# Where the first router products, the last output projection and the first weight split stand between attention and feed-forward

### What is the reference?

```python
def _L0_cond_ref(x, mask, Wq, Wo):              # x: (16, 256, 512)
    q = jnp.transpose(x, (0, 2, 1)) @ Wq.T
    ...
    attn = jax.nn.softmax(logits, axis=-1)
    ctx = jnp.einsum('bhqk,bhkd->bhqd', attn, qh)
    ctx = ctx.transpose(0, 2, 1, 3).reshape(B, T, D)
    return jnp.transpose(ctx @ Wo.T, (0, 2, 1))

def _L0_ffn_ref(hidden_states, W_router, W_sgate, Ws_gate_up, Ws_down, We_gate_up, We_down):
    x = hidden_states.reshape(-1, 512)          # 4096 tokens
    logits = x @ W_router.T
    probs = jax.nn.softmax(logits, axis=-1)
    rw, sel = jax.lax.top_k(probs, 2)
    ...
    sh = _silu_and_mul(x @ Ws_gate_up, I_SH) @ Ws_down
    shared_out = sh * jax.nn.sigmoid(x @ W_sgate.T)
    ...
    return (shared_out + sparse_out).reshape(orig_shape)

x = x + _L0_ffn_ref(_L0_cond_ref(x, cond_2048, Wq, Wo), ...)
```

### What does the change do?

The router's products move into a function `route(g)`, which writes group g to a bank of its own (the score banks). Groups 0 and 1 are placed after the first and the third of the last eight attention steps, groups 2 and 3 after the last step. In those steps the second pair of output projection products goes to another bank (`T_BANK[0]`), and waits for that bank's readers of the last probabilities, not for the first pair's readers. ScalarE copies the four groups' logits ahead of the high part of the first weights, and VectorE makes the low part after the first `AHEAD` steps of the router's chain. `lgT` moves in SBUF to the place of `lneg`.

```diff
+        L_BANK = bank[0:4]
...
-            def out_projection(b, w):
+            def out_projection(b, w, bank_=M_BANK):
...
+                def route(g):
+                    toks = slice(g * GRP, (g + 1) * GRP)
+                    if g == 0:
+                        pe.wait_ge(l_done, 1 + TILES * BH * (half + 1))
+                    pe.wait_ge(xlo_ok, 1 + DC * (BH * half + 2 * (g + 1)))
+                    for k in range(KT):
+                        o = L_BANK[g][0:RC, :]
...
+                    last.then_inc(lgT_mm, 1)
...
                     if at == 5 and behind:
-                        out_projection(before_b, 3)
+                        out_projection(before_b, 3, M_BANK if main else T_BANK[0])
...
-                    if at == 4 and behind:
+                    if at == 4 and behind and main:
                         pe.wait_ge(xlo_ok, 1 + DC * before_b + 1)
                         out_projection(before_b, 2)
+                    if at == 4 and behind and not main:
+                        pe.wait_ge(ev[1], 1 + 2 * (PG * m + s - at))
+                        pe.wait_ge(ev[0], 2 + 2 * (PG * m + s - at))
+                        out_projection(before_b, 2, T_BANK[0])
...
                 for s in range(PG, PG + GPB):
                     step_of(BPAIRS - 1, s, True, False, main=False)
-
-                pe.wait_ge(xlo_ok, 1 + DC * BH * (half + 1))
-                for g in range(NG):
-                    toks = slice(g * GRP, (g + 1) * GRP)
-                    if g >= 2:
-                        pe.wait_ge(lgT_ok, NG * half + g - 1)
...
+                    if s - PG in (0, 2):
+                        route((s - PG) // 2)
+
+                for g in (2, 3):
+                    route(g)
...
                 for s in range(PG, PG + GPB):
                     step_of(BPAIRS - 1, s, True, False, main=False)
+                    if s - PG in (2, 3):
+                        lgT_out(s - PG - 2)
+                for g in (2, 3):
+                    lgT_out(g)
                 split_gu_high((0, EARLY * half), 0, 2 * IW)
-
-                act.wait_ge(xlo_ok, 1 + DC * BH * (half + 1))
-                for g in range(NG):
-                    act.wait_ge(lgT_mm, NG * half + g + 1)
...
-                split_gu_low(half * NBLK, 0, 2 * IW)
-                dve.wait_ge(xlo_ok, 1 + DC * BH * (half + 1))
                 dve.wait_ge(lg_tr, half + 1)
...
                 assert count[0] == AHEAD
+                split_gu_low(half * NBLK, 0, 2 * IW)
```

More of the change, by code:

```diff
@@ L122, in adaln_ffn @@
             v = [sb(att, f"v{j}", [P, TC, D]) for j in range(2)]
+            with ExitStack() as end:
+                lgT = sb(end, "lgT", [RC, TOK])
             lneg = sb(att, "lneg", [P, RG, T])
@@ L143, in adaln_ffn @@
             with ExitStack() as rtr:
-                lgT = sb(rtr, "lgT", [RC, TOK])
                 lg = sb(rtr, "lg", [P, NT, RC])
@@ L605, in out_projection @@
                 for c in range(DC):
-                    last = nc.tensor.matmul(M_BANK[:, (w % 2) * D:(w % 2 + 1) * D], ctxT[:, c, w * P:(w + 1) * P],
+                    last = nc.tensor.matmul(bank_[:, (w % 2) * D:(w % 2 + 1) * D], ctxT[:, c, w * P:(w + 1) * P],
                                             woT[:, c, :], start=(c == 0), stop=(c == DC - 1))
@@ L642, in _ @@
             for half in range(HALVES):
+                def route(g):
[5 more added lines that the diff above has]
+                        o = L_BANK[g][0:RC, :]
+                        nc.tensor.matmul(o, wr_hi[:, k, :], xt_hi[:, k, toks], start=(k == 0), stop=False)
+                        nc.tensor.matmul(o, wr_hi[:, k, :], xt_lo[:, k, toks], start=False, stop=False)
+                        last = nc.tensor.matmul(o, wr_lo[:, k, :], xt_hi[:, k, toks], start=False, stop=(k == KT - 1))
+                    last.then_inc(lgT_mm, 1)
                 def step_of(i, s, behind, ahead_, main=True):
@@ L906, in sums_out, with x_high @@
                 nc.scalar.activation(rrT[:, :], M_BANK[:, :], ACT.Copy).then_inc(rr_ok, 1)
-            def x_high(b, bi, n):
+            def x_high(b, bi, n, bank_=M_BANK):
                 act.wait_ge(xo_done, 1 + DC * b + n + 1)
                 nc.scalar.activation(xt_hi[:, 2 * n:2 * n + 2, bass.ds(bi * D, D)],
-                                     M_BANK[:, :].rearrange("p (t d) -> p t d", d=D), ACT.Copy).then_inc(xhi_ok, 1)
+                                     bank_[:, :].rearrange("p (t d) -> p t d", d=D), ACT.Copy).then_inc(xhi_ok, 1)
             def split_gu_high(load, j, cols):
@@ L936, in _, with lgT_out @@
             for half in range(HALVES):
+                def lgT_out(g):
+                    act.wait_ge(lgT_mm, NG * half + g + 1)
+                    nc.scalar.activation(lgT[:, g * GRP:(g + 1) * GRP], L_BANK[g][0:RC, :], ACT.Copy).then_inc(lgT_ok, 1)
                 def step_of(i, s, behind, ahead_, main=True):
@@ L955, in step_of @@
                     if at == 5 and behind:
-                        x_high(before_b, before_bi, 1)
+                        x_high(before_b, before_bi, 1, M_BANK if main else T_BANK[0])
                     if at == 6 and ahead_:
@@ L983, in _ @@
                     step_of(BPAIRS - 1, s, True, False, main=False)
+                    if s - PG in (2, 3):
+                        lgT_out(s - PG - 2)
+                for g in (2, 3):
+                    lgT_out(g)
                 split_gu_high((0, EARLY * half), 0, 2 * IW)
-                act.wait_ge(xlo_ok, 1 + DC * BH * (half + 1))
-                for g in range(NG):
-                    act.wait_ge(lgT_mm, NG * half + g + 1)
-                    nc.scalar.activation(lgT[:, g * GRP:(g + 1) * GRP], R_BANK[g % 2][0:RC, :], ACT.Copy).then_inc(lgT_ok, 1)
                 act.wait_ge(rt_step, 1 + RT_STEPS * half + 3)
@@ L1127, in normalise, with x_low @@
                 nc.vector.tensor_tensor(ctxT[:, c, :], C_BANK[:, :], rrT[:, :], ALU.mult).then_inc(cn_done, 1)
-            def x_low(b, bi, n):
+            def x_low(b, bi, n, bank_=M_BANK):
                 cols = bass.ds(bi * D, D)
                 dve.wait_ge(xhi_ok, 1 + DC * b + n + 1)
-                nc.vector.tensor_tensor(xt_lo[:, 2 * n:2 * n + 2, cols], M_BANK[:, :].rearrange("p (t d) -> p t d", d=D),
+                nc.vector.tensor_tensor(xt_lo[:, 2 * n:2 * n + 2, cols], bank_[:, :].rearrange("p (t d) -> p t d", d=D),
                                         xt_hi[:, 2 * n:2 * n + 2, cols].bitcast(F32), ALU.subtract).then_inc(xlo_ok, 1)
@@ L1185, in step_of @@
                     if at == 5 and behind:
-                        x_low(before_b, before_bi, 1)
+                        x_low(before_b, before_bi, 1, M_BANK if main else T_BANK[0])
                     if main:
```

### Where does the old version spend its time?

The page is one execution under the profiler, slowest core; times in us unless marked ns, Lnnn a source line. Parts: engine busy times, 40 slices in busy tenths (PEclk is TensorE's granted clock), DMA queues, the critical chain, the costliest instruction groups (busy, mean ns, idle before and its releaser), DMA issues.

```text
span 2003.8 us, 36861 instructions
## 1 busy us (share of the span) xinstructions
PE 1947.9 (97%) x12780; PEld 1524.9 (76%) x12780; DVE 1122.8 (56%) x2309; ACT 924.8 (46%) x2034; POOL 358.0 (18%) x451
## 2 busy tenths in 40 slices
PE   7999999999999999999999999999999999999999
PEld 4666666688879999888766666667888799998887
DVE  5777777433334546534578777874333444564345
ACT  6888888421222334311168888873211233343111
POOL 3222220250000001112322222203400000011121
PEclk9999999999999999999999999999999999999999
DMA  5111200240113336412330000002301224363123
GB/s 185 44 44 45 84 2 33 84 147 29 44 39 115 121 123 207 143 42 69 126 116 7 7 12 7 2 33 102 130 29 44 70 95 150 120 215 109 33 73 126
DMA packets 87498, 160.67 MB, mean 80 GB/s; under 512 B 6713, under 2 KB 38457, under 8 KB 87346
## 3 DMA queue, kind: packets, MB, share of 16 engines
q1 hardware_dynamic: 66434, 86.44, 13.4%
q0 software_dynamic: 20640, 71.71, 10.8%
q10 hardware_dynamic: 272, 0.52, 0.1%
HBM read 101.50 MB, written 57.15 MB: 79 GB/s over the span
## 4 chain that ended last, share of the span: by engine, by line
PE 87%; ACT 6%; issue 3%; DVE 3%; DMA 0%; DVEq 0%; SPq 0%; ACTq 0%
PE bank L568 9%; PE bank L619 8%; PE bank L620 8%; PE bank L621 8%; PE bank L555 5%; PE bank L792 5%; PE bank L794 5%; PE bank L793 5%; PE bank L636 4%; PE bank L638 4%; PE bank L637 4%; PE bank L585 4%; ACT probs L892 3%; PE bank L530 3%; PE bank L811 3%
## 5 line engine op out<-in xcount | busy, mean ns | idle before, releaser
L892 ACT ACTIVATE probs<-lneg,nmax 128x512 f32<-128x512 f32 x512 | 364.7, 719 | 47.8 <-PE bank L568 39.4
L1103 DVE CUSTOM_DVE_ANT_0 lneg<-bank,bias 128x512 f32<-128x512 f32 x512 | 325.4, 685 | 48.7 <-PE bank L555 41.6
L568 PEld LDWEIGHTS bank<-ident,probs 128*128 128x128 f32 x2048 | 221.4, 141 | 102.1 <-issue 53.3
L928 ACT ACTIVATE hid<-bank 128x512 f32<-128x512 f32 x88 | 52.7, 599 | 503.2 <-PE bank L621 491.5
L568 PE MATMUL bank<-ident,probs 128*128 128x128 f32 x2048 | 281.5, 281 | 1.5 <-DVE pT L1111 1.5
L619 PE MATMUL bank<-xt_hi,gu_hi 128*128 128x512 f32 x704 | 278.4, 395 | 0.0
L621 PE MATMUL bank<-xt_hi,gu_lo 128*128 128x512 f32 x704 | 278.1, 395 | 0.0
L620 PE MATMUL bank<-xt_lo,gu_hi 128*128 128x512 f32 x704 | 278.0, 395 | 0.0
L1151 DVE TENSOR_TENSOR hid<-bank,hid 128x512 f32<-128x512 f32 x88 | 60.9, 692 | 312.8 <-PE bank L621 308.5
L792 PE MATMUL bank<-gu_hi,xe_hi 128*128 128x352 f32 x584 | 195.1, 334 | 9.7 <-issue 6.4
L1111 DVE COPY pT<-bank 128x512 f32<-128x512 f32 x256 | 164.6, 685 | 59.4 <-PE bank L568 59.4
(11 more groups left out here) (160 smaller groups left out, 3201.2 us busy)
## 6 DMA issues: line engine op xcount, KB each, us to landing
raw_gu<-in_L_ffn_We_gate_up POOLq DMA_DIRECT2D x28, 704.0 KB, 5.8
xin<-rows SPq DMA_DIRECT2D x75, 256.0 KB, 2.6
rows<-ye SPq DMA_DIRECT2D x73, 256.0 KB, 2.0
rows<-filler SPq DMA_DIRECT2D x7, 1792.0 KB, 8.4
raw_dn<-in_L_ffn_We_down POOLq DMA_DIRECT2D x14, 512.0 KB, 4.5
out<-acc SPq DMA_DIRECT2D x7, 1024.0 KB, 4.4
acc<-in_x SPq DMA_DIRECT2D x6, 1024.0 KB, 8.0
raw_gu<-in_L_ffn_Ws_gate_up SPq DMA_DIRECT2D x8, 768.0 KB, 5.3
```

The source lines that it names most:

```text
L568: last = nc.tensor.transpose(T_BANK[r % 2][:, k * P:(k + 1) * P], probs[:, r, k * P:(k + 1) * P], ident[:, :])
L892: nc.scalar.activation(probs[:, r, :], lneg[:, r, :], ACT.Exp, bias=nmax[:, n:n + 1], scale=-1.0, accum_out=rsum[:, n:n + 1]).then_inc(e_d ...
L1103: nc.vector.tensor_tensor_reduce(out=lneg[:, r, :], in0=S_BANK[r][:, :], in1=bias[:, s % TC, :], scale=-1.0, scalar=BIG, op0=ALU.add, op1= ...
```

### How long did it take before?

| | before |
|---|---|
| median of three runs | 2004.05 us (2001.7 to 2004.92) |
| profiled execution, its own time / span | 2005.41 us / 2003.8 us |
| TensorE (PE) busy | 1947.9 us, 97% of the span |
| VectorE (DVE) / ScalarE (ACT) / GpSimd (POOL) busy | 1122.8 / 924.8 / 358.0 us |
| chain that ended last, by engine | PE 87%, ACT 6%, issue 3%, DVE 3% |
| first half: last router product (`L732`) starts | 366.99 us, 0.40 us long |
| first half: first product of the shared expert (`L619`) starts | 384.69 us |

### What did the forecast say?

TensorE was taken to set the time where the change acts: four waits of 4.29 us less 0.37 for ScalarE's split give 3.9 us per half, 7.8 for both, so 2004.05 becomes 1996.2 us, range 1993.0 to 1999.6.

### Did it help?

About level: a run takes 0.45% less time than it did.

| | before | after |
|---|---|---|
| median of six runs | 2004.04 us (2001.70 to 2004.96) | 1995.76 us (1993.49 to 1997.48) |
| ratio of after to before | | 0.9955, 95% interval 0.9945 to 0.9966 |
| profiled execution, its own time / span | 2005.41 / 2003.8 us | 1993.49 / 1991.7 us |
| TensorE busy | 1947.9 us, 97% | 1943.9 us, 98% |

The kernel is 8.3 us faster by its medians; by the interval of the ratio it is 6.8 to 11.0 us.

The account below looks back on a forecast made before the run.

Parts of the forecast that it names:

- Which waits go: TensorE, each half: router group 0 fills the first wait, group 1 the second, second bank ends third, group 2 covers fourth.
- the first two waits: TensorE's waits for the last probabilities, 0.51 us, and the context, 0.96 us; router groups 0 and 1 should fill them.
- The fourth wait: TensorE's second 1.41 us wait for the reading of the last projection's bank; router group 2 should cover it.
- What the waits are worth: TensorE's four waits sum to 4.29 us per half; last router product near 363.1 instead of 367.4 us.
- the third: TensorE's first 1.41 us wait for the reading of the last projection's bank; the second bank should end it.
- What the later splits cost: ScalarE's 2.86 us split, against 2.49 us idle, costs about 0.37 us; VectorE's low part comes just before TensorE wants it.
- The rest of VectorE's chain: VectorE's remaining router chain comes about 1 to 2 us earlier instead of 4; the shared expert's two free banks hide it.
- What is given back: After the tails: a TensorE busy for 97% of the span passes the gain on.
- The sum: 4.29 less 0.37, or 3.9 us per half, 7.8 us for both: 2004.05 becomes 1996.2 us.
- The way to the other side: Both splits wholly in series, 2.86 and 3.47 against 4.29 us: costs 2.0 us a half, 2008 us; slower: chance 0.04.

### Why was the prediction right?

The change made the kernel faster by 8.3 us (2004.04 to 1995.76 us; by the interval 6.8 to 11.0), because TensorE, which sets the time between attention and feed-forward, no longer stops there four times in each half to wait for ScalarE and VectorE. In the traces the stretch from the tail's first transposed probabilities to the shared expert's first product fell from 42.33 to 37.52 us in each half: 4.81 us, of which 4.17 us was idle time (5.35 to 1.18 us) and 0.64 us was time counted as busy (36.98 to 36.34 us).

- **Which waits go.** The prediction was that all four waits are filled or removed: group 0 of the router fills the wait for the last probabilities, group 1 the wait for the context, a second bank ends the wait between the two pairs of projection products, and the next group, which needs only earlier batches, covers the last. All four are gone from the trace. With the second bank alone the kernel before took 2000.8 us and the stretch lost 1.67 us; with that bank taken back the changed kernel took 1997.9 us and the 1.41 us wait returned; with all router groups behind the attention it took 1998.2 us, the first two waits returned, and the fourth stayed filled. The fourth wait was not taken away alone; its 1.58 us are a difference.
- **What the waits are worth.** The prediction added the idle times, 0.51, 0.96, 1.41 and 1.41 us, to 4.29 us. They were worth 4.94 us: by so much fell the time from the transposed sums to the last router product (21.68 to 16.74 us). This term of the sum was too small: an idle time counts from the end of the last product, but in a packed run the next product starts before that end. The eight projection products of a pair take 1.97 us as a row; packed, they occupied 1.63 us (half of the 3.26 us from the first of sixteen to the next work). A stop shows what the next product would have covered. Measured from start to start, less the same work's time when packed (for the third, 3.38 us from one pair's start to the next, less 1.63), the four stops come to 0.76, 1.03, 1.75 and 1.78, or 5.32 us. That is 0.38 us too much, because filling has a price: at three places where one kind of product now follows another without a stop, the next start came only after 0.32, 0.33 and 0.43 us, against 0.23 us within a run of router products.
- **What the later splits cost.** The prediction took 0.37 us a half, the split's 2.86 us less ScalarE's idle 2.49 us, and no wait for the low part. With both splits put back early the stretch was 37.31 us instead of 37.52: the cost is 0.21 us. This term was too large for a like reason: ScalarE's rows overlap too, and from the start of the last logits copy to the exponential it took 3.24 us with the split between and 3.01 us without. TensorE did not wait for the low part, though with only 0.34 us to spare, where the prediction had 0.6.
- **The rest of VectorE's chain.** It was to end 1 to 2 us earlier in place of 4, and to be hidden. Counted from the start of the stretch its last step began 2.8 us earlier (44.48 against 47.25 us): 1.7 us of it stood at the step right behind the low part, and the rest is a wait of 1.09 us for TensorE's placing products that is gone. It was hidden: TensorE's gate and up products of the shared expert show no wait in either kernel.
- **What is given back.** Nothing that the traces can tell: between the two tails both kernels take 955.0 us, and from the second to the end 622.0 and 622.3 us; other kernels with the same work there took 953.0 to 954.4 and 621.8 to 622.7 us.
- **The sum.** 3.9 us a half became 4.81 in the traces, 7.8 became 9.6 for both. That the forecast of 1996.2 us came within 0.5 us of the median of 1995.76 us is luck in part: the medians show 8.3 us of the traces' 9.6, and the interval holds both. The time ahead of the first tail varies by over 3 us (339.2 to 342.7 us in six profiles of six kernels, with the same work in the same order), and the runs of the changed kernel span 4.0 us, so single runs cannot settle one microsecond here.
- **The way to the other side** was that both splits come wholly into series and cost 2 us a half net. They did not: ScalarE's stood almost wholly in the time in which it had waited for the logits, and VectorE's ended before TensorE wanted the low part.

Two sentences of the Trainium skill bear on the term for the waits. The Trainium skill's "TensorE: Matmul & The Clock Gate" (section "Step-by-step: what each phase is for") says that the drain of one matmul overlaps the fill of the next, so that only an isolated one shows it; the trace agrees, with router products 0.39 to 0.40 us long that start 0.23 us apart. The Trainium skill's "Perfetto Trace Analysis" (section "Tensor Engine Instruction (MATMUL, LD_WEIGHTS)") says that the profiler's end of such an instruction is computed and not observed; no run here tests that, but by it too starts are the safer measure.

### What carries over to other kernels?

Where an engine that sets the time stops between short dependent steps, look for work whose inputs were ready long ago, and place it exactly in the stops; here two of four independent token groups placed in the stops gave 1.7 us a half, a third, freed from a wait for batches that it does not read, 1.6 us, and a free bank 1.7 us. Measure such a stop from start to start, against the same work packed, and take off what the fill costs in its new place: four waits of 4.29 us idle measured 5.32 us so and were worth 4.94 us. Moving a neighbour's work out of the way is worth checking alone: here both later splits, which look like part of the gain, cost 0.21 us a half.

### What did the runs show of the hardware that was not expected?

Stopping costs TensorE more than its idle time in the profile: one wait of 1.41 us idle, taken away alone, gave 1.67 us in each half, and put back alone cost 1.68 us. And filling a stop is not free: the first router product right behind the projection held TensorE 0.43 us to the next start, behind a wait only 0.23 us; why, no run shows. The granted clock was 1.00 in the stretch with the waits and without them, the level of 2.4 GHz, so none of this came from the clock.
